# Local attention: rounding q and k on GpSimd in place of ScalarE, and the token shift issued in blocks 1, 3 and 5

## The chip, the cores and the metric

The program runs on one core of a Trainium2 chip. The metric is the device time of one execution in microseconds (us). The engines of the core are named as in the profile: PE (TensorE, with its weight loads as PEld), ACT (ScalarE), DVE (VectorE), POOL (GpSimd) and SP (SyncE, which issues DMAs here). Each engine works through its own queue in order and waits on semaphores; nothing else orders the engines against each other.

## The reference, cut to what matters

The network has four parts in sequence: a linear attention, a mixture of experts, a retention layer, and two local-attention transformer layers. The change touches the attention half of each local-attention layer alone. There x is 16 sequences of 256 tokens with 128 features, and there are 8 heads of 64 and a window of 64 tokens:

```python
h = shift_token(x)                       # the upper 64 features come from the token before
q, k, v = jnp.split(h @ wqkv, 3, axis=-1)
q = l2norm(q) * qs; k = l2norm(k) * ksc
q, k = rotary_xpos(q, k)
o = local_attention(q, k, v)             # softmax over this window and the one before
x = x + o @ wo
```

## The kernel before, in words

Each layer calls `local_layer` once. Its attention half works on chunks of 512 tokens (8 chunks per layer, index g), each cut into 4 tiles of 128 tokens (index t) and into 16 units (one head of one sequence), taken as 8 pairs p. All engines run the same list of steps (`steps`, L1603): step g projects chunk g, does the attention of chunk g-1 and finishes chunk g-2. The first step of a layer only projects, the second projects and attends, six do all three, and the last two only attend and finish. A step has eight blocks (blk 0 to 7); two blocks belong to one tile. The order inside a block is written out by hand for each engine; there is no planner.

Per tile, in an even block: PE projects q and k into two PSUM banks (`project_qk`, L1660), ACT squares them (`squares`, L1815), DVE multiplies them with the rotary tables into R (`rotate`, L1918). POOL adds the two rotated halves in place (L1646, two instructions, 128x512 each). In the odd block ACT turns the sums of squares (DVE, `lengths`) into a scale (`norms`, L1822), and POOL multiplies R with it (L1653, two instructions). One tile later, in an odd block, PE transposes that tile of R (`turn`, L1683), and ACT copies the result from PSUM to QK (`keep_rows`, L1836, two activations) and once more, rounded to fp32r, from QK to QKr (L1843, two activations). At blk 1 the tile turned and kept is tile 3 of the chunk before; at blk 3, 5 and 7 it is tile 0, 1 and 2 of chunk g.

QKr feeds only `maxima_scores` (PE, L1700): single-pass scores from which DVE takes each row's maximum (`maxima`, L1937). PE may not start pair p before DVE has taken the maxima of pair p-1 (`max_r`), and in blocks 2 and 6, where pairs 4 and 0 begin a new half, not before two more tiles are rounded (`qkr_r`). In blocks 1 and 5 DVE splits eight units' maxima into two bf16 parts (`split_maxima`, a cast at L1971 and a subtraction at L1973); PE transposes them (`turn_maxima`), ACT copies them back (`maxima_rows`), and PE adds them with the masks to the exact scores. ACT takes the exponentials and the denominators, PE multiplies with the values, and DVE normalises (`normalise`, L1949). At blk 4 PE forms the output of chunk g-2 (`output`, L1769); it first waits until both halves of tile 2 are rotated, since it takes over a bank that they were read from.

The projection's input is the shifted x as two fp32r parts, hs_hi and hs_lo, double buffered by chunk. DVE makes them for the next chunk in four instructions (`shift_part`, L1900): part 0 writes the lower 64 partitions of hs_hi (L1906), part 1 the upper ones (L1908), parts 2 and 3 the same halves of hs_lo as x minus hs_hi (L1911, L1913). Part 3 releases `shifted`, on which PE waits before the first projection of the next step. Before the change DVE issues part t at the end of odd block 2t+1, part 3 thus in blk 7, after everything else of the step.

Of the kernel before, what the change touches and what calls it, by code (L numbers as in the profile page):

```python
# [11 lines left out]
ALU = mybir.AluOpType  # L12
ACT = mybir.ActivationFunctionType
AX = mybir.AxisListType

P = 128
# [21 lines left out]
NB = INNER // P  # L38
# [1531 lines left out]
def local_layer(k, l, shared):  # L1570
# [5 lines left out]
    with ExitStack() as big:  # L1576
# [4 lines left out]
        with ExitStack() as ctx:  # L1581
# [50 lines left out]
            @block.sync  # L1632
            def _(sp):
                for n in names:
                    sp.dma_start(w[n][:], k.dram[n][l]).then_inc(w_in, 16)

            @block.gpsimd
            def _(pool):
                def step(g, par, project, attend, finish):
                    if project:  # L1640
                        for t in range(NTILE):
                            n, i = NTILE * g + t, t % 2
                            halves = R[:, i, :, :, :].rearrange("p q c (h z d) -> p q c h z d", z=2, d=DH // 2)
                            wait_alone(k, pool, rotated, 2 * n + 2)
                            for z in range(2):
                                nc.gpsimd.tensor_tensor(halves[:, :, 0, :, z, :], halves[:, :, 0, :, z, :],  # L1646
                                                        halves[:, :, 1, :, 1 - z, :], ALU.add).then_inc(summed, 1)
                            wait_alone(k, pool, summed, 2 * n + 2)
                            wait_alone(k, pool, rnorm, n + 1)
                            for qk in range(2):  # L1650
                                x = R[:, i, qk, 0, :].rearrange("p (h d) -> p h d", d=DH)
                                scale = rn[:, i, qk * HEADS:(qk + 1) * HEADS].rearrange("p (h o) -> p h o", o=1)
                                nc.gpsimd.tensor_tensor(x, x, scale.to_broadcast([P, HEADS, DH]), ALU.mult).then_inc(normed, 1)  # L1653

                steps(pool, step)

# [153 lines left out]
            @block.scalar  # L1810
            def _(act):
                nc.scalar.preload_act_table_set(LNEXP)
                act.wait_ge(made, L)

                def squares(g, t):  # L1815
                    n = NTILE * g + t
                    for qk, bank in enumerate((BA, BB)):
                        act.wait_ge(proj, 2 * n + qk + 1)
                        need(act, clipped, n)
                        nc.scalar.activation(sq[:, qk, :], ps[bank][:], ACT.Square).then_inc(squared, 1)  # L1820

                def norms(g, t):  # L1822
                    n, i = NTILE * g + t, t % 2
                    act.wait_ge(clipped, n + 1)
                    nc.scalar.activation(ss[:, i, :], ss[:, i, :], ACT.Ln, scale=float(2 ** LN_SHIFT)).then_inc(logged, 1)
                    act.wait_ge(logged, n + 1)
                    need(act, normed, 2 * n - 2)
                    nc.scalar.activation(rn[:, i, :], ss[:, i, :], ACT.Exp, scale=-0.5, bias=lnb[:, 0:1]).then_inc(rnorm, 1)  # L1828

                def keep_rows(c, par, t):  # L1830
                    n = NTILE * c + t
                    for qk, bank in enumerate((BB, BA)):
                        act.wait_ge(turned, 2 * n + qk + 1)
                        if qk == 0 and t % 2 == 0:
                            need(act, st_mm, NU * (c - 2) + NPAIR * (t // 2 + 1))
                        nc.scalar.activation(QK[par][:, qk * NB:(qk + 1) * NB, t * P:(t + 1) * P],  # L1836
                                             ps[bank][:].rearrange("p (a b) -> p a b", a=NB), ACT.Copy).then_inc(qk_r, 1)
                    if t % 2 == 0:
                        need(act, s_mm, NU * (c - 1) + NPAIR * (t // 2 + 1))
                    for qk in range(2):  # L1840
                        cc = (slice(None), slice(qk * NB, (qk + 1) * NB), slice(t * P, (t + 1) * P))
                        act.wait_ge(qk_r, 2 * n + qk + 1)
                        nc.scalar.activation(QKr[cc], QK[par][cc], ACT.Copy).then_inc(qkr_r, 1)  # L1843

                def keep_values(g, par, t):
                    act.wait_ge(v_mm, NTILE * g + t + 1)
                    if t % 2 == 0:
                        need(act, av_mm, NU * (g - 2) + NPAIR * (t // 2 + 1))
                    nc.scalar.activation(VA[par][:, t, :, 0:DH], ps[BA][:].rearrange("p (h d) -> p h d", d=DH),
                                         ACT.Copy).then_inc(v_sb, 1)  # L1850

                def maxima_rows(c, half):
                    act.wait_ge(mT_mm, 2 * c + half + 1)
                    nc.scalar.activation(mT[half][DH:DH + P // 4, :], ps[BM][DH:DH + P // 4, :].bitcast(BF16)[:, 0:SEQ], ACT.Copy).then_inc(mT_r, 1)

                def weights(c, p):
                    for u in (2 * p, 2 * p + 1):
                        act.wait_ge(st_mm, NU * c + u + 1)
                        need(act, av_mm, NU * c + u - 3)
                        nc.scalar.activation(PT[:, u % 4, :], ps[BT + u % 2][:, 0:KW + P], ACT.Exp,  # L1860
                                             scale=QK_SCALE).then_inc(pt_r, 1)

                def denominators(c, p):
                    act.wait_ge(av_mm, NU * c + 2 * p + 2)
                    need(act, o_r, NPAIR * c + p - 1)
                    nc.scalar.activation(rd[:, p % 2, :], ps[BO + p % 2][DH:P, :], ACT.Ln).then_inc(ld_r, 1)  # L1866
                    act.wait_ge(ld_r, NPAIR * c + p + 1)
                    nc.scalar.activation(rd[:, p % 2, :], rd[:, p % 2, :], ACT.Exp, scale=-1.0).then_inc(rd_r, 1)  # L1868

                def step(g, par, project, attend, finish):  # L1870
                    now = (g, par, project, attend, finish)
                    for blk in range(2 * NTILE):
                        t = blk // 2
                        if project and blk % 2 == 0:
                            squares(g, t)
                        dn = staged(*now, blk, 4)
                        if dn and blk % 2:
                            denominators(dn[0], dn[2])
                        if project and blk % 2:
                            keep_values(g, par, t)  # L1880
                        rows = turned_at(g, par, project, attend, blk)
                        if attend and blk in (2, 6):
                            maxima_rows(g - 1, blk // 4)
                        if dn and blk % 2 == 0:
                            denominators(dn[0], dn[2])
                        sc = staged(*now, blk, 2)
                        if sc:
                            weights(sc[0], sc[2])
                        if blk % 2 and rows:
                            keep_rows(*rows)  # L1890
                        if project and blk % 2:
                            norms(g, t)

                steps(act, step)

            @block.vector
            def _(dve):
# [77 lines left out]
                def step(g, par, project, attend, finish):  # L1975
                    now = (g, par, project, attend, finish)
                    for blk in range(2 * NTILE):
                        t = blk // 2
                        if project and blk % 2 == 0:
                            rotate(g, t)  # L1980
                        if finish and blk == 5:
                            add_output(g - 2)
                        mx = maxima_at(g, project, attend, blk)
                        if mx:
                            maxima(*mx)
                        if attend and blk in (1, 5):
                            split_maxima(g - 1, blk // 4)
                        nr = staged(*now, blk, 4)
                        if nr:
                            normalise(*nr)  # L1990
                        if project and blk % 2 == 0:
                            lengths(g, t)
                        if project and blk % 2:
                            shift_part(g + 1, 1 - par, t)

                steps(dve, step)

# [240 lines left out]
```

## Time and profile before

| | before |
|---|---|
| runs shown | 1610.75, 1610.89, 1614.65 us (median 1610.89) |
| profiled execution | 1612.32 us, of which the span from the first to the last instruction is 1610.4 us |
| PE busy over the span | 1351.8 us (84%) |
| DVE busy | 1127.7 us (70%) |
| ACT busy | 925.5 us (57%) |
| POOL busy | 615.0 us (38%) |
| local attention, layer 0 | 712.7 to about 1040 us of the span |
| local attention, layer 1 | 1155.6 to about 1502 us of the span |
| one full step | 39.62 us (938.41 to 978.03, PE's first projection to the next one) |

Times in the rows are microseconds from the start of the span. A row of the timeline gives start, duration, engine, line, operation, tiles, and in brackets how long the engine had been idle before it and which instruction released it. Two instructions of one line in succession are merged into one row (x2). A busy PE is not a PE at its peak, since the ends of matmuls are modelled.

### The profile page before, as it was taken

The page shows a single profiled execution, that of the slowest core. Times are in us where ns is not written, and L with a number is a line of the kernel's source. Part 1 is how long each engine was busy: PE and PEld are TensorE (multiplying, and loading weights), DVE is VectorE, ACT ScalarE, POOL GpSimd, SP SyncE. Part 2 cuts the span into 40 slices and gives each one's busy share as a digit, 9 for nine tenths or more (in the row PEclk, how much of TensorE's full clock was granted, in tenths as well). Part 3 has the DMA queues.
Part 4 walks back from the last instruction along what each step waited for, and adds up shares of the span by engine and source line. Part 5 has one row for each costly group of instructions (what it writes and reads, how often), then busy time and mean ns, then how long its engine had stood idle before and what let it go on. Part 6 is the DMA issues. An engine that isn't in the chain of part 4 may idle for free. (4 is left out here: it accounts for less than half of the span.)

```text
span 1610.4 us, 23578 instructions
## 1 busy us (share of the span) xinstructions
PE 1351.8 (84%) x6852; PEld 867.9 (54%) x6852; DVE 1127.7 (70%) x2600; ACT 925.5 (57%) x1755; POOL 615.0 (38%) x532
## 2 busy tenths in 40 slices
PE   6799999748359975977999999978779999999787
PEld 3233333346248862435777777733357777778333
DVE  1399999669449866657888888634478888886344
ACT  5532332245136641756888888834358888888443
POOL 0153443156726665125544444120155444441000
PEclk9999999858779996988999999999979999999998
DMA  3600000031112214000000000000000000000001
GB/s 115 235 1 1 1 0 1 13 106 44 48 68 66 85 35 157 1 20 1 1 2 1 0 1 0 1 28 0 20 1 1 2 1 0 1 0 1 0 0 52
DMA packets 35439, 44.76 MB, mean 28 GB/s; under 512 B 5668, under 2 KB 25281, under 8 KB 35344
## 3 DMA queue, kind: packets, MB, share of 16 engines
q1 hardware_dynamic: 30736, 35.22, 6.7%
q0 software_dynamic: 4608, 8.47, 1.7%
q8 instruction: 35, 0.57, 0.1%
q14 instruction: 60, 0.49, 0.1%
HBM read 23.60 MB, written 21.12 MB: 28 GB/s over the span
## 5 line engine op out<-in xcount | busy, mean ns | idle before, releaser
L1646 POOL TENSOR_TENSOR R<-R 128x512 f32<-128x512 f32 x128 | 161.9, 1285 | 181.7 <-DVE R L1925 181.7
L1653 POOL TENSOR_TENSOR R<-R,rn 128x512 f32<-128x512 f32 x128 | 132.9, 1059 | 232.8 <-ACT rn L1828 232.5
L1925 DVE TENSOR_TENSOR R<-bank,tab 128x1024 f32<-128x1024 f32 x128 | 151.3, 1219 | 86.0 <-ACT sq L1820 85.8
L1757 PE MATMUL bank<-PT,VA 128*128 128x192 f32 x512 | 132.2, 340 | 0.0
L1955 DVE TENSOR_TENSOR OT<-bank,rd 64x256 f32<-64x256 f32 x256 | 106.3, 415 | 17.6 <-ACT rd L1868 15.8
L1860 ACT ACTIVATE PT<-bank 128x320 f32<-128x320 f32 x256 | 98.2, 436 | 23.9 <-PE bank L1745 20.3
L1194 POOL DMA_INDIRECT expert_rows<-Yt,xin x80 | 82.5, 1032 | 67.3 <-DVE Yt L1167 49.3
L616 DVE TENSOR_TENSOR_SCAN S<-beta,U 128x512 f32<-128x512 f32 x64 | 100.0, 1584 | 0.0
L1758 PE MATMUL bank<-PT,VA 128*128 128x128 f32 x512 | 98.4, 274 | 0.0
L1946 DVE CUSTOM_DVE_ANT_0 masked<-bank,mask_q 128x192 bf16<-128x192 f32 x256 | 90.2, 352 | 0.4
L1758 PEld LDWEIGHTS bank<-PT,VA 128*128 128x128 f32 x512 | 90.2, 190 | 0.0
L1670 PE MATMUL bank<-wqkv_hi,hs_hi 128*128 128x512 f32 x128 | 60.1, 469 | 34.0 <-DVE hs_lo L1913 28.0
L1820 ACT ACTIVATE sq<-bank 128x512 f32<-128x512 f32 x128 | 70.9, 589 | 29.4 <-PE bank L1670 28.2
L1944 DVE CUSTOM_DVE_ANT_0 masked<-bank,mask_q 128x128 bf16<-128x128 f32 x256 | 73.2, 286 | 16.4 <-PE bank L1714 7.0
L1868 ACT ACTIVATE rd<-rd 64x512 f32<-64x512 f32 x128 | 80.7, 631 | 4.1
L1866 ACT ACTIVATE rd<-bank 64x512 f32<-64x512 f32 x128 | 76.1, 595 | 10.8 <-PE bank L1758 8.6
L1932 DVE TENSOR_REDUCE ss<-sq 128x16 f32<-128x1024 f32 x64 | 78.0, 1219 | 1.6
L1757 PEld LDWEIGHTS bank<-PT,VA 128*128 128x128 f32 x512 | 77.4, 191 | 3.0
L887 POOL DMA_INDIRECT expert_slots<-tok_rows,dst x64 | 64.2, 1003 | 32.6 <-issue 18.0
L1836 ACT ACTIVATE QK<-bank 128x512 f32<-128x512 f32 x128 | 70.4, 608 | 9.3 <-PE bank L1696 9.3
L1843 ACT ACTIVATE QKr<-QK 128x512 fp32r<-128x512 f32 x128 | 74.8, 648 | 0.0
L1696 PE MATMUL bank<-ident,R 128*128 128x128 f32 x512 | 72.4, 287 | 0.6 <-DVE R L1925 0.6
(307 smaller groups left out, 3603.8 us busy)
## 6 DMA issues: line engine op xcount, KB each, us to landing
expert_slots<-empty SPq DMA_DIRECT2D x8, 650.0 KB, 6.4
xin<-expert_slots SPq DMA_DIRECT2D x8, 650.0 KB, 4.0
expert_rows<-empty SPq DMA_DIRECT2D x8, 512.0 KB, 6.7
pair_rows<-expert_rows SPq DMA_DIRECT2D x16, 256.0 KB, 3.7
expert_raw<-w1e_dram SPq DMA_DIRECT2D x9, 256.0 KB, 2.8
expert_raw<-w2e_dram SPq DMA_DIRECT2D x9, 256.0 KB, 3.0
tok<-x_dram SPq DMA_DIRECT2D x8, 256.0 KB, 4.7
out_dram<-tok_out SPq DMA_DIRECT2D x8, 256.0 KB, 2.5
```

The source lines that it names most:

```text
L616: nc.vector.tensor_tensor_scan(S[i][:], beta[i % 2][:, chunk(c)], U[i // 2][:], 0.0, ALU.mult, ALU.add).then_inc(s_scan, 1)
L1194: nc.gpsimd.indirect_dma_start(k.ys[:, :], bass.IndirectOffsetOnAxis(ap=ids, axis=0), Yt[:, s % 3, t, :], None, bounds_check=2 * T - 1, oo ...
L1646: nc.gpsimd.tensor_tensor(halves[:, :, 0, :, z, :], halves[:, :, 0, :, z, :], halves[:, :, 1, :, 1 - z, :], ALU.add).then_inc(summed, 1)
L1653: nc.gpsimd.tensor_tensor(x, x, scale.to_broadcast([P, HEADS, DH]), ALU.mult).then_inc(normed, 1)
L1757: nc.tensor.matmul(bank[:, o:o + KW], VA[par][:, 2 * s, h, :], pt[:, 0:KW], start=True, stop=True)
L1758: nc.tensor.matmul(bank[:, o + P:o + SEQ], VA[par][:, 2 * s + 1, h, :], pt[:, KW:KW + P], start=False, stop=True, skip_group_check=True).t ...
L1860: nc.scalar.activation(PT[:, u % 4, :], ps[BT + u % 2][:, 0:KW + P], ACT.Exp, scale=QK_SCALE).then_inc(pt_r, 1)
L1868: nc.scalar.activation(rd[:, p % 2, :], rd[:, p % 2, :], ACT.Exp, scale=-1.0).then_inc(rd_r, 1)
L1925: nc.vector.tensor_tensor(R[:, i, qk, :, :].rearrange("p c (h d) -> p c h d", d=DH), x, y.to_broadcast([P, 2, HEADS, DH]), ALU.mult).then_ ...
L1932: nc.vector.tensor_reduce(ss[:, i, :], sq[:].rearrange("p q (h d) -> p (q h) d", d=DH), AX.X, ALU.add).then_inc(sums_r, 1)
L1946: nc.vector.tensor_tensor_reduce(masked[:, v % 2, KW:2 * KW], bank[:, KW:2 * KW], mask[:, KW:2 * KW], -1.0, FAR, ALU.add, ALU.min, nm[:, 2 ...
L1955: m = nc.vector.tensor_tensor(OT[par][i * DH:(i + 1) * DH, b, s * SEQ:(s + 1) * SEQ], ps[BO + p % 2][0:DH, i * SEQ:(i + 1) * SEQ], rd[:, p ...
```

## The change

ACT no longer writes QKr. POOL does, with two `tensor_tensor` multiplications by one per tile; the one is a column of ones of VA, broadcast over the whole 128x512 operand. POOL's queue, which before took sum and scale of tile t together, now goes per iteration t: round tile t-2, scale tile t-1, sum tile t (at t = 0 and 1 the tiles rounded are 2 and 3 of the chunk before, at t = 0 the tile scaled is its tile 3). DVE issues shift parts 0 and 1 together at the end of blk 1, part 2 in blk 3 and part 3 in blk 5.

```diff
             @block.gpsimd
             def _(pool):
+                one = VA[0][:, 0, 0, DH:DH + 1].rearrange("p (a b) -> p a b", a=1)
+
+                def round_rows(c, par, t):
+                    n = NTILE * c + t
+                    wait_alone(k, pool, qk_r, 2 * n + 2)
+                    if t % 2 == 0:
+                        seen = NU * (c - 1) + NPAIR * (t // 2 + 1)
+                        if not isinstance(seen, int) or seen > 0:
+                            wait_alone(k, pool, s_mm, seen)
+                    for qk in range(2):
+                        cc = (slice(None), slice(qk * NB, (qk + 1) * NB), slice(t * P, (t + 1) * P))
+                        nc.gpsimd.tensor_tensor(QKr[cc], QK[par][cc], one.to_broadcast([P, NB, P]), ALU.mult).then_inc(qkr_r, 1)
+
+                def scale_rows(c, t):
+                    n, i = NTILE * c + t, t % 2
+                    wait_alone(k, pool, summed, 2 * n + 2)
+                    wait_alone(k, pool, rnorm, n + 1)
+                    ... (the two multiplications of L1653, unchanged)
+
+                def sum_halves(c, t):
+                    ... (the wait for rotated and the two additions of L1646, unchanged)
+
                 def step(g, par, project, attend, finish):
-                    if project:
-                        for t in range(NTILE):
-                            ... (sum and scale of tile t)
+                    for t in range(NTILE):
+                        if t > 1 and project:
+                            round_rows(g, par, t - 2)
+                        elif t < 2 and attend:
+                            round_rows(g - 1, 1 - par, t + 2)
+                        if t > 0 and project:
+                            scale_rows(g, t - 1)
+                        elif t == 0 and attend:
+                            scale_rows(g - 1, NTILE - 1)
+                        if project:
+                            sum_halves(g, t)
...
                 def keep_rows(c, par, t):
-                    if t % 2 == 0:
-                        need(act, s_mm, NU * (c - 1) + NPAIR * (t // 2 + 1))
-                    for qk in range(2):
-                        cc = (slice(None), slice(qk * NB, (qk + 1) * NB), slice(t * P, (t + 1) * P))
-                        act.wait_ge(qk_r, 2 * n + qk + 1)
-                        nc.scalar.activation(QKr[cc], QK[par][cc], ACT.Copy).then_inc(qkr_r, 1)
...
-                        if project and blk % 2:
-                            shift_part(g + 1, 1 - par, t)
+                        if project and blk in (1, 3, 5):
+                            for part in ((0, 1), (2,), (3,))[t]:
+                                shift_part(g + 1, 1 - par, part)
```

## Rows read from the trace of the kernel before

**Rows 1.** Windows, one full step: stretch, length, busy time (instructions) by engine, PEclk.
```profile
938.40:978.02 39.62, 37.15 (x288) 29.36 (x288) 32.76 (x105) 32.92 (x70) 18.34 (x17) 1.00 0.00 1
```

**Rows 2.** Tile hs_lo, who waited for it: us in total, times.
```profile
  PE bank L1670: 28.0, 16
```

**Rows 3.** Timeline of PE: start, us, line, operation [idle before <-releaser].
```profile
742.79 0.80 PE L1670 MATMUL bank<-wqkv_hi,hs_hi 128*128 128x512 f32 x1 [1.90 <-DVE hs_lo L1913]
...
952.40 0.33 PE L1710 MATMUL bank<-QKr 64*128 64x128 f32 x2
...
960.12 3.70 PE L1777 MATMUL bank<-OT,wo 128*128 128x512 f32 x8 [0.33 <-DVE R L1925]
...
970.53 0.29 PE L1743 MATMUL bank<-mT,sel 128*128 128x128 bf16 x2 [0.30 <-ACT mT L1854]
...
976.35 0.38 PE L1758 MATMUL bank<-PT,VA 128*128 128x128 f32 x2
978.03 0.49 PE L1670 MATMUL bank<-wqkv_hi,hs_hi 128*128 128x512 f32 x1 [1.30 <-DVE hs_lo L1913]
```

**Rows 4.** Timeline of ACT: the copies from PSUM to QK in blocks 1, 3, 7.
```profile
945.55 1.09 ACT L1836 ACTIVATE QK<-bank 128x512 f32<-128x512 f32 x2
...
954.45 1.09 ACT L1836 ACTIVATE QK<-bank 128x512 f32<-128x512 f32 x2
...
975.27 1.09 ACT L1836 ACTIVATE QK<-bank 128x512 f32<-128x512 f32 x2
```

**Rows 5.** Timeline of DVE, blocks 1 to 4 of the same step.
```profile
946.95 0.18 DVE L1971 CAST hl<-nm 128x16 bf16<-128x16 f32 x1
947.16 0.17 DVE L1973 TENSOR_TENSOR hl<-nm,hl 128x16 bf16<-128x16 f32 x1
947.26 0.85 DVE L1955 TENSOR_TENSOR OT<-bank,rd 64x256 f32<-64x256 f32 x2
948.14 0.42 DVE L1906 TENSOR_SCALAR hs_hi<-H 64x512 fp32r x1
948.81 2.35 DVE L1925 TENSOR_TENSOR R<-bank,tab 128x1024 f32<-128x1024 f32 x2 [0.25 <-ACT sq L1820]
...
952.05 0.08 DVE L1946 DVE_READ_ACCUMULATOR2_ANT nm<- 128x1 f32 x1
...
956.29 0.42 DVE L1908 TENSOR_SCALAR hs_hi<-H 64x510 fp32r x1
957.71 2.36 DVE L1925 TENSOR_TENSOR R<-bank,tab 128x1024 f32<-128x1024 f32 x2 [0.99 <-ACT sq L1820]
```

**Rows 6.** Timeline of POOL around block 1 of the same step.
```profile
942.55 2.51 POOL L1646 TENSOR_TENSOR R<-R 128x512 f32<-128x512 f32 x2 [2.14 <-DVE R L1925]
948.28 2.18 POOL L1653 TENSOR_TENSOR R<-R,rn 128x512 f32<-128x512 f32 x2 [3.22 <-ACT rn L1828]
```

**Rows 7.** Timeline of POOL and DVE in layer 0's first step, two places.
```profile
726.09 2.52 POOL L1646 TENSOR_TENSOR R<-R 128x512 f32<-128x512 f32 x2 [1.11 <-DVE R L1925]
727.10 0.29 DVE L1935 TENSOR_SCALAR ss<-ss 128x16 f32<-128x16 f32 x1
727.43 1.46 DVE L1908 TENSOR_SCALAR hs_hi<-H 64x510 fp32r<-64x510 f32 x1
...
732.28 3.05 POOL L1646 TENSOR_TENSOR R<-R 128x512 f32<-128x512 f32 x2 [0.81 <-DVE R L1925]
733.50 0.68 DVE L1911 TENSOR_TENSOR hs_lo<-H,hs_hi 64x512 fp32r<-64x512 f32 x1
```

**Rows 8.** Groups by line, then durations by line in ns (min/median/max).
```profile
L1653 POOL TENSOR_TENSOR R<-R,rn 128x512 f32<-128x512 f32 x128 | 132.9, 1059 | 232.8 <-ACT rn L1828 232.5
L1843 ACT ACTIVATE QKr<-QK 128x512 fp32r<-128x512 f32 x128 | 74.8, 648 | 0.0
...
L1302 POOL TENSOR_SCALAR wqkv_hi<-wqkv_raw x6: 1480/1492/1671, 632.3 to 1068.2; 128x512 fp32r<-128x512 f32 x6
L1305 POOL TENSOR_TENSOR wqkv_lo<-wqkv_raw,wqkv_hi x6: 1263/1272/1288, 633.9 to 1069.9; 128x512 fp32r<-128x512 f32 x6
```

More of the change, by code:

```diff
@@ L1638, in _ @@
             def _(pool):
-                def step(g, par, project, attend, finish):
-                    if project:
-                        for t in range(NTILE):
[L1642 to L1649, printed above, removed]
-                            for qk in range(2):
-                                x = R[:, i, qk, 0, :].rearrange("p (h d) -> p h d", d=DH)
-                                scale = rn[:, i, qk * HEADS:(qk + 1) * HEADS].rearrange("p (h o) -> p h o", o=1)
-                                nc.gpsimd.tensor_tensor(x, x, scale.to_broadcast([P, HEADS, DH]), ALU.mult).then_inc(normed, 1)
+                one = VA[0][:, 0, 0, DH:DH + 1].rearrange("p (a b) -> p a b", a=1)
@@ new lines, in scale_rows @@
+                def scale_rows(c, t):
+                    n, i = NTILE * c + t, t % 2
+                    wait_alone(k, pool, summed, 2 * n + 2)
+                    wait_alone(k, pool, rnorm, n + 1)
+                    for qk in range(2):
+                        x = R[:, i, qk, 0, :].rearrange("p (h d) -> p h d", d=DH)
+                        scale = rn[:, i, qk * HEADS:(qk + 1) * HEADS].rearrange("p (h o) -> p h o", o=1)
+                        nc.gpsimd.tensor_tensor(x, x, scale.to_broadcast([P, HEADS, DH]), ALU.mult).then_inc(normed, 1)
@@ new lines, in sum_halves @@
+                def sum_halves(c, t):
+                    n, i = NTILE * c + t, t % 2
+                    halves = R[:, i, :, :, :].rearrange("p q c (h z d) -> p q c h z d", z=2, d=DH // 2)
+                    wait_alone(k, pool, rotated, 2 * n + 2)
+                    for z in range(2):
+                        nc.gpsimd.tensor_tensor(halves[:, :, 0, :, z, :], halves[:, :, 0, :, z, :],
+                                                halves[:, :, 1, :, 1 - z, :], ALU.add).then_inc(summed, 1)
@@ L1837, in keep_rows @@
                                              ps[bank][:].rearrange("p (a b) -> p a b", a=NB), ACT.Copy).then_inc(qk_r, 1)
-                    if t % 2 == 0:
-                        need(act, s_mm, NU * (c - 1) + NPAIR * (t // 2 + 1))
-                    for qk in range(2):
-                        cc = (slice(None), slice(qk * NB, (qk + 1) * NB), slice(t * P, (t + 1) * P))
-                        act.wait_ge(qk_r, 2 * n + qk + 1)
-                        nc.scalar.activation(QKr[cc], QK[par][cc], ACT.Copy).then_inc(qkr_r, 1)
                 def keep_values(g, par, t):
```

## The prediction

> **What bounds the kernel now.** I read the busy time of one full step first, then PE's idle gaps in it, then the three other engines beside those gaps, and last the two places where POOL and DVE already get in each other's way.
>
> The step shows PE busy for 37.15 of 39.62 us, with DVE and ACT near 33 and POOL at 18 [rows 1]. PE is the pacing engine, and what it loses is about 2.5 us a step. More than half of that is one wait: at the start of each step PE stands until the last part of the next chunk's shift is written, 1.30 us in the step shown [rows 3]. The waits for hs_lo come to 28.0 us in 16 places [rows 2]: one at the start of each layer, which stays, two of 1.90 at the second step of each layer, and twelve of about 1.3 at the full steps. The rest of PE's loss is small: 0.33 before the output for the rotation of tile 2, and 0.30 for the transposed maxima in blk 6 [rows 3], with as much in blk 2.
>
> But PE also hangs on DVE without an idle time that shows it. In blk 3 it starts pair 5 at 952.40 [rows 3]; DVE finished the maxima of pair 4, on which that start depends, at 952.13 [rows 5]. The slack is 0.27 us. DVE's chain up to there begins with the rotation of tile 1 at 948.81, for which it had been idle 0.25 us only. So DVE can lose some 0.5 us between blk 1 and that rotation; beyond it PE stops.
>
> **The change part by part.**
>
> *The shift, earlier.* Part 3 goes from blk 7 to blk 5, so PE's wait at the start of the step goes. What is late next: PE's own last multiplication ends at 976.73 [rows 3], and the first projection also needs tile 2 copied to QK, done at 976.36 [rows 4]. What parts 0 and 2 themselves wait for (the values projected a step before, hs_hi from blk 1) is long there. Neither is later than 976.73, so 978.03 - 976.73 = 1.30 us a step is gained, 12 x 1.3 = 15.6. At the two second steps the copy of tile 2 comes last, and about 1.1 of the 1.90 is gained each: 2.2.
>
> *ACT without the rounding.* Eight activations of 0.65 leave each step [rows 8], 5.2 us of ACT. ACT is not the bound, so most of it only widens its idle time. Squares and transposed maxima come a little earlier: the wait of 0.30 in blk 6 shrinks by about 0.2 [rows 3], 12 x 0.2 = 2.4. The same in blk 2 and the 0.33 before the output would add about 0.5 a step, if DVE were not late there; below it is.
>
> *POOL's rounding.* Not shown before, so bounded: an op with one full and one broadcast operand takes 1.06 on POOL, with two full operands 1.27, a scalar op writing fp32r 1.49 [rows 8]. Nothing excludes less than 1.06, but then only the stalls below shrink with it. The operand of ones is broadcast, so I take 1.05: 2.1 us a tile. POOL's queue holds it. In the step shown the sum of tile 0 ends at 945.06 [rows 6], the copy of tile 3 at 946.64 [rows 4]; rounding runs 946.7 to 948.8, the scale of tile 0 behind it to 950.9 (before to 950.46). Its transposition comes two blocks later. Likewise in the other blocks, and PE needs rounded rows 1 us or more after they are there. Queued behind the new wait for the copy are scale and sum, and both have that room. In the first step of each layer rounding tile 1 follows a sum and is late for pair 0, in all about +0.5 a layer.
>
> *What POOL's new place does to DVE.* In the first step DVE's L1908, 0.42 us elsewhere [rows 5], takes 1.46: it was issued at 727.43, when the second of POOL's sums had just begun, and ended with it plus 0.42. Before it L1935 too was held for about 0.1 until POOL's first sum ended, and the 0.04 us gap behind it was enough for POOL to go first [rows 7]. So such a DVE instruction stands until POOL's running one is over, and POOL's next one comes before DVE's next one. The other way round, L1911 (two operands in SBUF) stretched POOL's sum to 3.05 from 2.52 [rows 7]. In the full steps before, these DVE instructions fell where POOL was idle. Now POOL works from 946.7 to 950.9 without a gap, and in that stretch DVE has the cast (946.95), the subtraction, and both parts of hs_hi (before 948.14) [rows 5].
>
> Worked through: the cast stands until rounding's first half is over, 947.65, and ends at 947.8. The subtraction stands behind the second half, to 948.85. The normalisation reads PSUM and runs through, to 949.7. Part 0 meets the first half of the scale, ends at 950.15; part 1 stands behind the second half, ends at 951.45. The rotation of tile 1 starts there in place of 948.81: 2.65 late, and pair 5 on PE 2.4 late. In blk 3 all this is late together; the copy of tile 0 ends at 955.54 + 2.4 = 957.95 [rows 4], rounding runs 958.0 to 960.1, and part 2 (0.68, two SBUF operands), due there at 958.95, stands behind its second half and ends at 960.65. The rotation of tile 2 starts there in place of 957.71, and PE's output, which waits for it, is 2.95 late [rows 3]. From then on nothing is added: during the 3.7 us of the output DVE catches up, in blk 5 part 3 comes just ahead of POOL, and blk 7 has no such instruction left.
>
> Bounds of this term: none if the two do not meet (0.0), 1.2 if POOL does not hold up DVE instructions with two SBUF operands (then the rotation of tile 1 is 1.8 late and pair 5 1.5, but part 2 costs nothing more), 2.95 as worked, 3.9 with rounding at 1.27 us an op. The rows show the stall itself for exactly part 1, but for the subtraction only the opposite order, so I take 2.6, nearer the upper end.
>
> The Trainium skill (SBUF — State Buffer, "SBUF: two separate sides") says that VectorE and GpSimd share one pair of ports as an exclusive lock, held for the whole instruction by whichever started first, and that it takes in VectorE instructions with two SBUF inputs when GpSimd reads SBUF. By that rule the subtraction and part 2 stand as well, and the sum would go by 2.95 a step; the rows agree for part 1, and for two inputs show only the order in which VectorE came first.
>
> *Sum.* 12 full steps x (2.6 - 1.3 - 0.2) = +13.2; second steps -2.2; first steps +1.0; the last steps of each layer about 0, since ACT's relief there stands against POOL's longer rounding. Total +12. Against the profiled execution's own 1612.3 (span 1610.4 and 1.9 around it, 1.4 over the median of the runs) that is 1624.
>
> **The rivals.**
>
> *DVE goes through.* If part 1 slips in right behind part 0 (their gap was never seen with POOL waiting), the rotation of tile 1 is 0.7 late, pair 5 0.45, and the output hardly; a step then gains 1.35, in all -12 x 1.35 - 2.2 + 1.0 = -17. If the two do not meet at all, the other ACT relief comes on top and a step gains 1.9: -24. So 1588 to 1595, say 1592. For it speaks that a sum of POOL was held up instead of DVE at 732.28 [rows 7]; against it the 1.46 of precisely L1908.
>
> *A draw.* Two SBUF operands do not wait for POOL: 12 x (1.2 - 1.5) - 2.2 + 1.0 = -5, 1608. For it speaks that no row shows such an instruction standing, against it that the pair plainly shares something, since POOL's sum was stretched by one.
>
> *POOL's rounding is dearer.* At 1.27 an op the stall is 3.9 a step: 12 x (3.9 - 1.5) - 1.2 = +28, 1640. At 1.49 rounding and scale also press on the next sum, and 1648 is possible. For it speaks the fp32r output of L1305 and L1302, against it the broadcast operand.
>
> *The change doesn't do what it says:* the wait for the shift goes, but the projection then stands on the copy of tile 2. The rows leave it 0.37 us of room, so I give it nothing of its own.
>
> **How the numbers follow.** Forecast 0.48 (own range 1615 to 1634), dearer rounding 0.12, draw 0.13, DVE goes through 0.27. A measurement of this kernel can tell 0.3%, about 4.8 us, from no change. Slower: the forecast nearly whole and the dearer one, 0.59. The draw is mostly within, with a bit of its neighbours: 0.13. Faster: 0.28. The range takes the dear end to 1640 and the fast one down to 1590, leaving out a tenth at either side.
>
> **What would show it.** In full steps L1908's 0.42 (or 64x510 group mean) grows towards 1.4, the cast and the subtraction towards 0.8 and 1.0, and a step lasts about 40.7. The wait of PE for hs_lo should be left at the layers' starts alone; the idle time should move to pair 5 in blk 3 (PE waiting for nm) and to the output in blk 4 (waiting for R). POOL's rounding rows should be at 1.05. The prediction is wrong if these DVE rows keep their durations, if a step falls under 39.6, or if PE comes to stand on qkr_r.

## The result, and the profile after

The changed kernel takes 1627.1 us in the median of ten runs, against 1613.0 for the kernel before in the same session: a ratio of 1.0086, 95% interval 1.0064 to 1.0108. The forecast was 1624. The profiled execution of the changed kernel, on which the rows below rest, took 1623.2 us (span 1621.3 against 1610.4, 10.9 longer where the medians are 14.1 apart). ACT is busy 869.6 us (925.5 before), POOL 751.9 (615.0), DVE 1164.5 (1127.7), and PE 1352.3 (1351.8).

Windows of the changed kernel, one full step each, columns as in [rows 1] (PEclk, the granted clock, is the third number from the end):

```profile
818.47:858.20 39.73, 37.16 (x291) 29.32 (x290) 35.21 (x106) 29.40 (x62) 27.00 (x24) 1.00 0.01 2
858.20:900.16 41.96, 38.77 (x292) 30.99 (x290) 34.28 (x106) 29.53 (x62) 27.19 (x24) 0.96 0.01 2
900.16:939.89 39.73, 37.16 (x292) 29.32 (x290) 35.20 (x106) 29.40 (x62) 26.99 (x24) 1.00 0.00 0
...
1308.03:1349.37 41.34, 37.44 (x291) 29.43 (x290) 35.40 (x106) 29.41 (x62) 26.98 (x24) 1.00 0.00 1
1349.37:1390.67 41.30, 38.73 (x291) 30.79 (x290) 35.02 (x106) 29.63 (x62) 26.58 (x24) 0.96 0.00 0
```

Below, an engine "stands" while it waits, and a "return" is where the loop over the chunks goes back to its start; two of a layer's six full steps begin with one. There are two kinds of step. An undisturbed one takes 39.73 us, 0.1 more than before [rows 1]. The others take 41.3 to 42.1. Ten full steps, five in a row in each layer, come to 406.9 us, against 396.6 for the same ten before. Five undisturbed steps carry 0.6 of the 10.3 us between, the five others 9.7. Three of these have a clock of 0.96, and their PE is busy 1.6 us longer for the same work, 4.8 in all; of the other 4.9, 4.3 are idle time of PE and 0.6 a longer busy time in the two steps whose clock stayed up.

The undisturbed step first. DVE, blocks 1 to 4, answering to [rows 5], and POOL beside it, answering to [rows 6]:

```profile
908.57 0.94 DVE L1992 CAST hl<-nm 128x16 bf16<-128x16 f32 x1
909.55 0.97 DVE L1994 TENSOR_TENSOR hl<-nm,hl 128x16 bf16<-128x16 f32 x1
910.44 0.84 DVE L1976 TENSOR_TENSOR OT<-bank,rd 64x256 f32<-64x256 f32 x2
911.31 0.46 DVE L1927 TENSOR_SCALAR hs_hi<-H 64x512 fp32r x1
911.78 1.17 DVE L1929 TENSOR_SCALAR hs_hi<-H 64x510 fp32r x1
912.98 2.36 DVE L1946 TENSOR_TENSOR R<-bank,tab 128x1024 f32<-128x1024 f32 x2
...
920.47 0.84 DVE L1932 TENSOR_TENSOR hs_lo<-H,hs_hi 64x512 fp32r<-64x512 f32 x1
921.28 2.35 DVE L1946 TENSOR_TENSOR R<-bank,tab 128x1024 f32<-128x1024 f32 x2
```

```profile
908.44 2.04 POOL L1650 TENSOR_TENSOR QKr<-QK,VA 128x512 fp32r<-128x512 f32 x2 [1.65 <-ACT QK L1863]
910.44 2.23 POOL L1659 TENSOR_TENSOR R<-R,rn 128x512 f32<-128x512 f32 x2
...
919.72 2.49 POOL L1650 TENSOR_TENSOR QKr<-QK,VA 128x512 fp32r<-128x512 f32 x2 [1.82 <-issue]
```

The cast, 0.18 before, lasts 0.94: it ends as the first half of the rounding ends. The subtraction, 0.17 before, lasts 0.97 and ends with the second half. Part 1 lasts 1.17 in place of 0.42, behind the second half of the scale. (POOL's idle time put down to issue lies ahead of a rounding that waits for ACT's copy like the others; nothing is read from it.) What PE makes of it, all its idle times in that step, answering to [rows 3]:

```profile
905.24 0.33 PE L1737 MATMUL bank<-QKr 64*128 64x128 f32 x2 [0.21 <-DVE nm L1967]
910.57 0.29 PE L1792 MATMUL bank<-identb,hl 128*32 128x128 bf16 x2 [0.52 <-DVE hl L1994]
914.26 0.50 PE L1706 MATMUL bank<-wqkv_hi,hs_hi 128*128 128x512 f32 x1 [0.58 <-DVE R L1946]
916.36 0.33 PE L1737 MATMUL bank<-QKr 64*128 64x128 f32 x2 [1.14 <-DVE nm L1967]
```

Gone are the waits for hs_lo (1.31), for the transposed maxima (0.33 and 0.30) and before the output (0.33), 2.27 together. New are 0.52 + 0.58 + 1.14 = 2.24. In this kernel the exchange is even.

In the disturbed steps of layer 0 ACT stands for nothing that the profile shows, right where its queue goes back to the start of the loop (ACT, first squares of a pass):

```profile
861.11 0.60 ACT L1847 ACTIVATE sq<-bank 128x512 f32<-128x512 f32 x1 [2.51 <-issue]
863.29 0.60 ACT L1847 ACTIVATE sq<-bank 128x512 f32<-128x512 f32 x1 [1.59 <-issue]
```

PE's timeline shows what follows:

```profile
863.11 0.50 PE L1706 MATMUL bank<-wqkv_hi,hs_hi 128*128 128x512 f32 x1 [0.75 <-DVE R L1946]
...
866.26 0.33 PE L1737 MATMUL bank<-QKr 64*128 64x128 f32 x2 [2.18 <-DVE nm L1967]
...
867.52 1.83 PE L1723 MATMUL bank<-ident,R 128*128 128x128 f32 x8
```

The eight transpositions take 1.83 us at 867.52, and 1.07 elsewhere (at 1306.11 in the same kernel). The window there:

```profile
867.50:870.90 3.40, 3.40 (x20) 3.40 (x17) 3.07 (x15) 2.63 (x7) 1.08 (x2) 0.53 0.00 0
```

For 3.4 us after the stand the clock is at its lower level, 1.2 in place of 2.4 GHz. In layer 1 it is DVE that stands at the return, with the clock staying up, where it is idle 1.24 us in a step without one (at 1351.08):

```profile
1393.98 2.35 DVE L1946 TENSOR_TENSOR R<-bank,tab 128x1024 f32<-128x1024 f32 x2 [2.64 <-issue]
```

At 1366 the clock falls behind the three ordinary stands of a step without a return.

### The profile page after: what moved, and what is told of

It is laid out like the page before. It is cut to its first block and busy times, and to the rows that moved or that the text cites. A ratio compares the mean times of both kernels' runs of the same rounds, so it can differ in the third digit from the quotient of the medians.

```text
span 1621.3 us, 23648 instructions
## 1 busy us (share of the span) xinstructions
PE 1352.3 (83%) x6852; PEld 868.2 (54%) x6852; DVE 1164.5 (72%) x2600; ACT 869.6 (54%) x1627; POOL 751.9 (46%) x660
## 5 line engine op out<-in xcount | busy, mean ns | idle before, releaser
L1650 POOL TENSOR_TENSOR QKr<-QK,VA 128x512 fp32r<-128x512 f32 x128 | 139.4, 1110 | 140.3 <-ACT QK L1863 96.6
L1847 ACT ACTIVATE sq<-bank 128x512 f32<-128x512 f32 x128 | 76.6, 598 | 62.3 <-PE bank L1697 48.9
L2115 DVE SCALAR_TENSOR_TENSOR Uf<-bank,vec,Gg 128x512 f32<-128x512 f32 (+1 forms) x48 | 36.0, 750 | 52.2 <-PE bank L2067 52.2
```

Of the source, the lines that this page charges most:

```text
L1650: nc.gpsimd.tensor_tensor(QKr[cc], QK[par][cc], one.to_broadcast([P, NB, P]), ALU.mult).then_inc(qkr_r, 1)
```

## Experiments

Two theories first. **Clash:** the forecast's mechanism, DVE standing behind POOL's new work, makes the whole loss. **Loop:** the clash only eats the gain, and the loss is what an engine stands at when it goes back to the start of the loop's code. After the first four runs a third part was added, the **clock**. Three edits are varied. The places of the shift, here the later ones of the second group (the first group uses the change's `((0, 1), (2,), (3,))`):

```diff
-                        if project and blk % 2:
-                            shift_part(g + 1, 1 - par, t)
+                        if project and blk in (1, 3, 5):
+                            for part in ((0,), (1,), (2, 3))[t]:
+                                shift_part(g + 1, 1 - par, part)
```

The place of an engine's code, moved by waits that are met already (here ACT; two such waits make one instruction):

```diff
                 act.wait_ge(made, L)
+                for _ in range(40 if l == 0 else 2):
+                    act.wait_ge(made, L)
```

And the loop written out:

```diff
-                with eng.Fori(0, NCH // 2 - 1) as x:
+                for x in range(NCH // 2 - 1):
```

What was measured, with both kernels for comparison. "Step" is a full step without a return, "return" the steps that hold one (layer 0; layer 1), "falls" the steps under a clock of 1.00 among the ten full steps of the one profiled execution, "fetch" the packets of the instruction queue q14 on the page.

| kernel | ratio to before [95%] | step | return | falls | fetch |
|---|---|---|---|---|---|
| before | 1 | 39.6 | 39.6; 39.7 | 0 | 60 |
| changed | 1.0086 [1.0064, 1.0108] | 39.73 | 42.0; 41.4 | 3 | 71 |
| shift only | 0.9984 [0.9969, 0.9999] | 39.02 | 40.2; 40.6 | 0 | 60 |
| rounding only | 1.0100 [1.0079, 1.0121] | 40.23 | 41.6; 40.3 | 0 | 71 |
| changed, ACT code moved | 1.0071 [1.0049, 1.0092] | 39.72 | 42.2; 43.2, 40.6 | 4 | 61 |
| changed, ACT and DVE code moved | 1.0077 [1.0052, 1.0102] | 39.72 | 41.4; 40.7 | 3 | 51 |
| shift later, ACT rounds | 0.9959 [0.9943, 0.9975] | 38.27 | 39.2; 39.8 | 0 | 60 |
| the same, code moved | 1.0026 [1.0007, 1.0045] | 38.27 | 38.7; 44.5 | 2 | 61 |
| before, ACT code moved | 1.0098 [1.0082, 1.0113] | 39.53 | 42.1; 39.7 | 0 | 71 |
| changed, shift later, code moved | 0.9987 [0.9971, 1.0003] | 38.42 | 38.5; 39.7 | 0 | 52 |
| changed, written out | 1.0057 [1.0039, 1.0076] | 39.54 | none | 4 | 55 |
| before, written out | 0.9939 [0.9922, 0.9956] | 38.75 | none | 0 | 54 |
| shift later, ACT rounds, written out | 0.9873 [0.9854, 0.9892] | 37.70 | none | 0 | 54 |
| changed, shift later, written out | 0.9903 [0.9885, 0.9920] | 38.23 | none | 0 | 55 |

**Shift only** (the change's places, ACT still rounds). 

> The kernel before with the new places of the shift alone: ACT still rounds, GpSimd keeps its old order. Clash theory (the loss of the change is DVE standing behind GpSimd's new work): almost no clash is left, only part 1 may stand behind the scale of tile 0 by some 0.8 us with 0.5 of slack, so 12 x 1.3 + 2.2 - 12 x 0.3 = 14 us are gained, ratio 0.991. Loop theory (about 9 us of the loss come where an engine goes back to the start of the loop's code and stands there): DVE, which no longer has the last part of the shift in blk 7, shows its stand of about 2.6 us at the return, 1.6 of it bare, at the two returns of layer 1 and perhaps of layer 0, so 3 to 6 us less, ratio 0.993 to 0.995.

Less came than either theory said. With ACT rounding, the cast takes 0.18 and the subtraction 0.18 again, but part 1 stands as long as in the changed kernel, behind the scale of tile 0 (DVE). That scale is work that POOL did before the change as well, so this stand comes of the shift's place alone:

```profile
911.31 0.42 DVE L1906 TENSOR_SCALAR hs_hi<-H 64x512 fp32r x1
911.74 1.17 DVE L1908 TENSOR_SCALAR hs_hi<-H 64x510 fp32r x1
```

PE waits 0.65 for it at pair 5, and 0.56 in place of 0.21 at pair 3 (blk 1), where DVE's maxima are late next once hs_lo is not. Returns cost 1.1 to 1.5, with DVE idle 2.3 to 2.6 us there against 1.4 in other steps.

**Rounding only** (the old places of the shift). 

> The changed kernel with the shift in its old places, a part in each odd block. Both theories: PE's waits of 1.3 us for hs_lo are back in full steps. Clash theory: cast and subtraction still stand 0.6 to 0.8 us longer each, pair 5 is 1.2 late, +14 us less 2 for ACT's relief, ratio 1.007. Loop theory: on top of it ACT stands at the two returns of layer 0 as in the changed kernel (2.5 and 1.6 us), some 2 to 3 us of it beyond the wait for hs_lo each time, ratio 1.010; a full step away from the returns stays as the clash theory says.

As the loop theory said, 1.0100. The cast takes 0.94 and the subtraction 0.97, so POOL's rounding alone makes these stands. A step is 0.6 longer. ACT stands 1.55 us at layer 0's returns, which costs 1.4 a return.

**Changed, ACT's code moved.** 

> The changed kernel with some waits that are met already put ahead of ACT's loop, so that ACT's code in the loop stands 20 instructions later; nothing else. Clash theory: no change, ratio 1.0086 as for the changed kernel. Loop theory: the two rows on ACT with 2.5 and 1.6 us of idle time put down to issue go at both returns of layer 0; DVE may then stand there itself with 1.6 bare as in layer 1, so the time falls by 1.5 to 5 us, ratio 1.0055 to 1.0075.

ACT's idle time put down to issue is gone, and 10 of 71 fetches with it: its stand was a matter of where the code lies. The time hardly moved: in layer 0 the two steps take 42.2 as before, 1.6 of it now from a clock that falls behind the stands in blocks 1 to 3; DVE stands instead of ACT (2.1 us, against 1.2 in other steps). Both returns of layer 1 have a fall of the clock here as well.

**Changed, code of ACT and DVE moved** (as above, DVE with 36 and 120 such waits behind its first four parts of the shift). 

> As the kernel before it, and DVE's code in the loops also stands later, by 18 instructions in layer 0 and 78 in layer 1. Clash theory: no change, ratio 1.0086. Loop theory: all four returns cost nothing, each step of the loop takes about 39.8 us, and the time is 9 us under that of the changed kernel, ratio 1.003; the added waits cost at most 1 us a layer.

Layer 0's returns cost nothing at pair 3 any more (0.22), layer 1's still 0.9, but the 9 us did not come back. The ten steps are 2.8 us shorter than in the changed kernel; three of them take 41.3 or 41.4 with a clock of 0.96, one of these (its fall is at 1370) without a return. The first two steps of layer 1, behind the 120 added waits, take 68.3 us in place of 64.4, where 1 a layer was allowed for, so the ratio says little of the returns. From here on the theory has three parts: clash, return, clock.

**Shift later, ACT rounds.** 

> The kernel before with only the shift moved, and to places where GpSimd is idle: part 0 in blk 1, part 1 in blk 3, parts 2 and 3 in blk 5; ACT rounds as before. Theory of clash, return and clock (DVE standing behind GpSimd makes PE stand 2.2 us in blocks 1 to 3 of each step, which eats the gain; the loop's returns cost 1 to 2 us each; and after such stands of PE the granted clock is 0.50 for 3.4 us in some steps, 1.6 us each): part 1 no longer stands 1.17 as in the shift-only run, PE's wait of 0.65 before pair 5 goes, a full step away from a return takes 38.4 us (39.02 there), returns still cost 1.1, no step of the loop has a clock under 1.00; the two attention loops together 672 us against 682.5 before, ratio 0.9935. Rival (the shift's place is worth nothing, since PE then waits for DVE's maxima anyway): 39.0 a step and 0.998 as in the shift-only run.

As expected in the step (38.27) and the clock; a return costs 0.9 in layer 0 and 1.5 to 1.6 in layer 1 (1.1 expected), and the ratio, 0.9959, is a little short of 0.9935. The shift's own place is worth 1.3 us a step when it stands behind none of POOL's work (part 1 takes 0.42).

**The same with the code of ACT and DVE moved.** 

> As the kernel before it, with the code of ACT and DVE standing later by waits that are met already. Clash, return and clock: the returns of layer 0 lose their 1.1 us, those of layer 1 at least 0.3 (0.9 was left there in the run with DVE's code moved), no falls of the clock since PE has no stands in blocks 1 to 3, the loops together 669 us, ratio 0.992. Rival (freed returns bring falls of the clock, as in the run with the changed kernel's code moved): no gain over the kernel before it, steps of 40 with a clock of 0.96.

Wrong for layer 1. Its layer 0 gained 0.4 a return, of 0.9. ACT had 2 such waits in layer 0 here and 120 in layer 1, and its code now lies badly in layer 1 (ACT there):

```profile
1300.70 0.60 ACT L1822 ACTIVATE sq<-bank 128x512 f32<-128x512 f32 x1 [2.67 <-issue]
1302.66 0.60 ACT L1822 ACTIVATE sq<-bank 128x512 f32<-128x512 f32 x1 [1.36 <-issue]
```

Two returns of 44.5 us follow, with PE standing 1.93 and 1.97 in the first and the clock falling behind it, for 6.8 us this time. With no such wait in layer 1, or with 2, ACT doesn't stand there in any of the other runs. The first two steps of layer 1 are 3 us longer too (68.1, and 65.1 in the run above).

**Before, ACT's code moved** (224 and 2 waits). 

> The kernel before, unchanged but for waits that are met already ahead of ACT's loop, so that its code in layer 0 stands 112 instructions later, as far from a multiple of 128 as in the changed kernel. If the place of the code makes ACT stand at the return: idle time put down to issue shows on ACT at both returns of layer 0 (about 1.6 before the second square; the 2.5 before the first partly behind PE's wait of 1.3 for hs_lo), these two steps take 41 us instead of 39.6, the rest is as before, ratio 1.001 to 1.003. If the stand is a matter of the changed kernel's GpSimd work: nothing, 1.000.

Nothing of the change is in this kernel, and layer 0's returns take 42.1 (ACT):

```profile
869.61 0.60 ACT L1822 ACTIVATE sq<-bank 128x512 f32<-128x512 f32 x1 [2.53 <-PE bank L1670]
871.83 0.60 ACT L1822 ACTIVATE sq<-bank 128x512 f32<-128x512 f32 x1 [1.62 <-issue]
```

So the place of the code makes the stand. The ratio is above the expected one. The first step of layer 0 took 35.2 us (27.7 before): ACT stands 7.8 us ahead of its first square in place of 2.9, so that many waits are not free, and the mean clock of that step is 0.60 in place of 0.81.

**Changed, shift later, code moved.** 

> The changed kernel (GpSimd rounds) with the shift as in the two first of these runs (part 0 in blk 1, part 1 in blk 3, parts 2 and 3 in blk 5) and with the code of ACT and DVE moved. Clash, return and clock: cast and subtraction still stand behind the rounding (0.9 each), part 1 no longer in blk 1; PE's waits in blocks 1 to 3 shrink from 2.2 to about 1.5, a full step takes 39.0 (39.7), and falls of the clock get rarer than the five of the run with the code moved, ratio 0.998 to 1.003. If only the number of GpSimd's operations counted, step and ratio would stay at 39.7 and 1.008.

Better than expected in the step; the ratio lies within what was expected. Part 1 has left block 1, the cast and the subtraction still stand (DVE):

```profile
906.83 0.94 DVE L1996 CAST hl<-nm 128x16 bf16<-128x16 f32 x1
907.80 0.96 DVE L1998 TENSOR_TENSOR hl<-nm,hl 128x16 bf16<-128x16 f32 x1
...
909.55 0.45 DVE L1929 TENSOR_SCALAR hs_hi<-H 64x512 fp32r x1
909.93 2.34 DVE L1950 TENSOR_TENSOR R<-bank,tab 128x1024 f32<-128x1024 f32 x2
```

PE's stands in blocks 1 to 3 fall to 0.51 + 0.68, a step from 39.72 to 38.42, and no full step has a lower clock. Against the run with the code of ACT and DVE moved (1.0077) only the shift's places differ.

**Changed, written out.** 

> The changed kernel with the loop over the chunks written out (three passes one after the other, no branch back), nothing else. Clash, return and clock: no idle time put down to issue on ACT or DVE after a return, since there is none; PE's stands of 2.2 us in blocks 1 to 3 stay in every step, so a step takes 39.7 with the clock at 1.00, or 41.3 where the clock falls to 0.50 for 3.4 us behind them, and falls stay (five of twelve steps in the run with the code moved); the two loops together 686 to 693 us (691.7 in the changed kernel, 682.5 before), ratio 1.003 to 1.008. If the returns alone made the loss beyond the clash: every step 39.7, ratio 1.001.

As expected: the ratio, 1.0057, is far from the 1.001 of the rival, by which the returns alone would make the loss beyond the clash. The clearest view of the clock. Windows of three successive full steps:

```profile
819.27:858.82 39.55, 37.05 (x291) 29.33 (x290) 35.18 (x106) 29.40 (x63) 26.95 (x25) 1.00 0.01 1
858.82:899.96 41.14, 38.64 (x291) 30.82 (x290) 35.24 (x106) 29.61 (x63) 26.60 (x25) 0.96 0.01 2
899.96:941.10 41.14, 38.64 (x290) 30.81 (x290) 35.09 (x106) 29.61 (x63) 26.55 (x25) 0.96 0.01 1
```

And PE's stands in the first two of them:

```profile
829.67 0.27 PE L1792 MATMUL bank<-identb,hl 128*32 128x128 bf16 x2 [0.60 <-DVE hl L1994]
833.27 0.50 PE L1706 MATMUL bank<-wqkv_hi,hs_hi 128*128 128x512 f32 x1 [0.51 <-DVE R L1946]
835.38 0.33 PE L1737 MATMUL bank<-QKr 64*128 64x128 f32 x2 [1.15 <-DVE nm L1967]
...
869.22 0.27 PE L1792 MATMUL bank<-identb,hl 128*32 128x128 bf16 x2 [0.60 <-DVE hl L1994]
872.82 0.50 PE L1706 MATMUL bank<-wqkv_hi,hs_hi 128*128 128x512 f32 x1 [0.50 <-DVE R L1946]
874.92 0.33 PE L1737 MATMUL bank<-QKr 64*128 64x128 f32 x2 [1.14 <-DVE nm L1967]
```

The stands are the same, 2.25 us; behind the second trio the clock falls (0.57 from 875.0 to 878.5), behind the first it doesn't. A step is 39.55 or 41.14 and nothing between. There is no return left, and none of the stands of 2.5 us.

**Before, written out.** 

> The kernel before with its loop written out. Clash, return and clock: nothing, since the returns of the kernel before lie hidden beside PE's wait of 1.3 us for hs_lo: every step 39.6, ratio 0.999 to 1.000. If the branch back cost something in the kernel before as well, the time falls by up to 4 us, 0.9975.

Not expected: every step is 0.8 shorter, not those of the returns alone:

```profile
821.89:860.63 38.74, 37.11 (x288) 29.29 (x288) 32.68 (x105) 32.86 (x71) 18.17 (x16) 1.00 0.01 2
```

PE is busy as before (37.11); its wait for hs_lo is 1.0 in place of 1.3, that for the transposed maxima 0.18, and those before pair 3 and the output are gone. In the loop the semaphore values come from registers, written out they are constants; which of the differences shortens the waits wasn't separated. Set beside this kernel, the change written out loses more than it does in the loop, 1620.6 against 1602.7 us: a step without a fall is 0.8 longer (39.55), since only 1.4 us of waits are there to be removed against 2.25 of new ones, and four of ten steps have a fall on top. So the even exchange holds in the loop alone, and a loss of this size doesn't need the returns.

**Shift later, ACT rounds, written out.** 

> The shift moved to blk 1, 3 and 5 where GpSimd is idle (ACT rounds), with the loop written out. Clash, return and clock: all full steps 38.3 us, those at the former returns too (39.2 in layer 0 and 39.8 in layer 1 with the loop), no clock under 1.00 in them, the two loops together 669 us, ratio 0.993. If the first steps behind a return are slow for another reason: 673 and 0.996 as with the loop.

```profile
857.33:895.03 37.70, 36.85 (x290) 29.25 (x290) 32.81 (x106) 32.62 (x71) 18.19 (x16) 1.00 0.01 2
```

The fastest kernel here: 1591.8 us, every full step 37.7 (38.3 expected), PE idle 0.85 of it.

**Changed, shift later, written out.** 

> The changed kernel (GpSimd rounds) with the shift in blk 1, 3 and 5 as in the kernel before this one, loop written out. Clash, return and clock: cast and subtraction still stand, PE's stands in blocks 1 to 3 stay at 1.5 us, all full steps 38.4 us and at most one fall of the clock, the loops together 671 us, ratio 0.994. If GpSimd's rounding were worth something once the shift is out of its way, it would beat the kernel with ACT's rounding by more than 0.2%.

Better than expected too, 0.9903, but 0.3% behind the kernel in which ACT rounds (38.23 against 37.70 a step). Relieving ACT doesn't pay for what POOL's rounding costs: PE's waits of 0.73 in the kernel in which ACT rounds are gone, and 1.20 for the cast, the subtraction and what follows them have come.

## Why the prediction was right, and where it missed

The time was right; its composition only in part, and that the parts missed and the parts not seen came out nearly equal was luck.

**The stall in block 1: right, shown.** Counted from PE's first projection of the step, the schedule put the end of the cast at 9.39, of the subtraction at 10.44, of part 0 at 11.74 and of part 1 at 13.04. Measured are 9.35, 10.36, 11.61 and 12.79. Pair 5 is 2.2 late (2.4 worked out). A small misreading is in it: in [rows 7] L1908 ends 0.28 after POOL's sum, not 0.42, and here part 1 ends 0.29 after the scale. The bound on whether an instruction with two SBUF operands waits is decided: the subtraction does. By the rule of the Trainium skill that was weighed there (SBUF — State Buffer, "SBUF: two separate sides") it should, and the trace agrees with its 0.97 against 0.17. A pair of roundings cost 2.04 where nothing disturbed it (2.1 taken).

**The stall in block 3: wrong.** Part 2 was to stand behind the second half of the rounding, and the output to wait 2.95. Its row shows 0.84, 0.16 over its 0.68: it came at 920.47, while the first half ran (to 920.76), and went in between the halves; POOL's second half took 1.49 in place of 1.04 instead. By the schedule's own times (part 2 due at 958.95, the first half over at 959.05) it should have got its turn there, as the cast did. The rotation of tile 2 is 1.8 late, no more than PE itself, and the output doesn't wait. The term of 2.6 a step measures 2.24.

**What is removed: too small.** 1.3 for hs_lo and 0.2 of ACT's relief were counted; 2.27 went, since both waits for the transposed maxima and the one before the output disappeared behind the new ones. Net, a step lost 0.1 in place of 1.1.

**The rest was not in the sum.** Of the 13.2 us that the twelve full steps were to lose, some 1.2 are there. In place of the others stand two things that the forecast had at nothing: the returns of the loop and the lower clock, 9.7 us of the ten steps' 10.3. What DVE needs at a return was there before, but lay beside the idle time that it had at the start of every step while PE waited for hs_lo (2.03 us at a return of layer 1, 1.86 in a step without one); the change takes that wait away, and the run with the shift alone moved shows DVE's 2.6 us uncovered. ACT's stand in layer 0 is another matter, that of moved code. Terms that missed and terms that were not seen nearly cancelled.

**First and second steps:** about -1.0 and -1.3 in all (+1.0 and -2.2 taken), from one execution in which these steps also differ by the clock. **Last steps:** taken as about 0; from the start of the sixth full step to the last output a layer is 1.5 us longer (74.16 against 72.69 in layer 0).

**The rivals.** That DVE goes through, or that instructions with two SBUF operands don't wait, is refuted by 0.94, 0.97 and 1.17. POOL's rounding isn't dearer: 1.04 an op where DVE doesn't hold it up. PE stands on qkr_r in no full step, but outside the first steps it does once a layer, 0.68 us in the step after the last projection (at 1029.87 and 1479.99), so this sign of being wrong did show there.

What stays open: why the same stands of PE bring the lower clock in some steps and not in others, so the share of a run that it costs can't be forecast from the rows; and how the place of the code decides which engine stands at a return.

## What to carry to other kernels

Here the work moved to GpSimd was paid for by VectorE where both worked on operands in SBUF at once. So lay the two engines' timelines side by side and put short VectorE instructions where GpSimd is idle: moving two parts of the shift by two blocks turned a loss of 0.1 us a step into a gain of 1.2 (written out, a loss of 0.8 into a gain of 0.5). Before a wait is removed, look what other idle time runs beside it, above all at the return of a loop, and try a short loop written out: the kernel before gained 0.6% by that alone. And stands of PE may cost more than their sum, since the clock can fall behind them.

## What the runs showed of the hardware

At a return ACT stood 2.5 to 2.7 us before its first square, and 1.4 to 1.6 more before the second, in some places of the code and not in others. The three kernels in which the second stand shows at layer 0's two returns fetched 71 packets, all others 61 or fewer; with DVE's code moved it was 61 where ACT stood at layer 1's returns, and 51 and 52 where it didn't stand. The Trainium skill (Runtime: NRT & Kernel Launch, "Instruction fetch mechanics") says that a taken branch to code outside the small window held on chip has to wait for a DMA fetch; the packets and the runs with moved code agree.

In full steps a fall of TensorE's clock to its lower level lasted 3.4 us and kept PE busy 1.6 us longer, and at the two returns of 44.5 us 6.8 us and about 3. It came only behind stands of PE, the three of the clash or those at a return, and the same stands often passed without it.

Besides the semaphores, work in SBUF ordered VectorE and GpSimd against each other. A VectorE instruction that already waited got its turn between two GpSimd instructions (part 2, issued at 920.47 during the first half of the rounding: 0.84 us, and the second half 1.49 in place of 1.04). One that came just after GpSimd's next had begun waited that one out (part 1, issued at 911.78, 0.34 after the scale's second half began: 1.17 in place of 0.42). The normalisation, which reads PSUM, took 0.84 beside POOL's scale, as long as where POOL was idle (0.85).
